# A weighted one-hot built in two wide VectorE passes through PSUM instead of four per-tile passes

### Which function is being tuned?

```python
ef = jnp.concatenate([x[source], x[target]], axis=1)
h = jax.nn.leaky_relu(layer_norm(ef @ w1 + b1, g1, be1), 0.2)
h = jax.nn.leaky_relu(layer_norm(h @ w2 + b2, g2, be2), 0.2)
h = h * edge_attr[:, None]
out = jax.ops.segment_sum(h, target, num_segments=N)
x = _layernorm(x + out, axis=-1)
```

### Which lines change?

The four passes, each a comparison and a multiplication for one tile with operands per partition, become one comparison over all four tiles and one multiplication over all four. The comparison reads the row of node numbers from PSUM, repeats it for the tiles, and writes its result into free columns of the same PSUM bank. It stands between the second norm's scaling and the normalisation of group k-2. The multiplication stands where the four passes stood, reads PSUM and writes `seg`. Between the two VectorE waits on a semaphore that the comparison raises.

```diff
         iota_ps = ps_t[1][:, 0:W]
+        hot_ps = ps_t[1][:, W:W + T * W].rearrange("p (t w) -> p t w", t=T)
...
                     if norm2:
                         dve_scale_shift2(ps_h[g5.buf], rstd[:, b, 1, :]).then_inc(u_ready[g5.place], 1)
+                    if norm2:
+                        rel = dst_rel[:].rearrange("p s k t -> p (s k t)")[:, bass.ds(r * (K * T) + (k - 5) * T, T)]
+                        nc.vector.tensor_tensor(hot_ps, iota_ps.unsqueeze(1).to_broadcast([P, T, W]),
+                                                rel.unsqueeze(2).to_broadcast([P, T, W]),
+                                                ALU.is_equal).then_inc(onehot_ready[g5.place], 1)
                     if norm1:
                         dve_normalise(g2_.buf, ps_c[g2_.buf], rstd[:, b, 0, :]).then_inc(cn_ready[g2_.place], 1)
...
                     if norm2:
-                        for t in range(T):
-                            tile = bass.ds(r * (K * T) + (k - 5) * T + t, 1)
-                            nc.vector.tensor_scalar(seg[:, g5.place, t, :], iota_ps,
-                                                    dst_rel[:].rearrange("p s k t -> p (s k t)")[:, tile],
-                                                    ew_all[:, tile], ALU.is_equal, ALU.mult)
+                        dve.wait_ge(onehot_ready[g5.place], g5.count)
+                        weight = ew_all[:, bass.ds(r * (K * T) + (k - 5) * T, T)]
+                        nc.vector.tensor_tensor(seg[:, g5.place, :, :], hot_ps,
+                                                weight.unsqueeze(2).to_broadcast([P, T, W]), ALU.mult)
                         dve.wait_ge(low_ready[g5.place], g5.count)
                         dve_leaky2(g5.place).then_inc(y_ready[g5.place], 1)
```

### What does the profiler show before the change?

One profiled execution on the slowest core, in us unless ns is written; L12 is line 12 of the kernel. 1 busy time (PEld: TensorE's weight loads), 2 busy tenths in 40 slices (PEclk: granted clock), 3 DMA queues, 4 the chain that ended last, 5 costly groups with the idle time before them and its releaser, 6 DMA issues.

```text
span 1084.4 us, 23961 instructions
## 1 busy us (share of the span) xinstructions
PE 831.2 (77%) x5674; PEld 659.0 (61%) x5674; DVE 934.9 (86%) x2819; ACT 758.3 (70%) x3843; POOL 750.7 (69%) x812
## 2 busy tenths in 40 slices
PE   4557888888877777777777777777778777777775
PEld 4545666666666665666656566666666656666565
DVE  3655899999998898889889888888988898898886
ACT  2436688778877777776767777777777767777665
POOL 2176777777777777777777777777777777777710
PEclk9767899999999999999999999999999999999988
DMA  7674333333333333333323333333333333333204
GB/s 187 179 204 123 87 91 88 89 89 87 80 87 88 79 86 89 82 82 89 88 76 89 89 81 84 89 85 80 89 87 81 86 87 87 80 87 89 54 16 119
DMA packets 110781, 100.59 MB, mean 93 GB/s; under 512 B 57614, under 2 KB 85771, under 8 KB 110712
## 3 DMA queue, kind: packets, MB, share of 16 engines
q0 software_dynamic: 25184, 51.63, 19.4%
q1 hardware_dynamic: 85504, 48.33, 16.7%
q10 hardware_dynamic: 72, 0.40, 0.2%
HBM read 88.25 MB, written 11.63 MB: 92 GB/s over the span
## 4 chain that ended last, share of the span: by engine, by line
POOL 63%; issue 23%; SPq 3%; DVE 3%; PE 3%; DMA 1%; ACT 1%; POOLq 1%; DVEq 0%; ACTq 0%
POOL a_src L526 63%; SPq L390 1%; SPq L400 1%; PE ps_h L729 1%; DMA dst_table<-tab_dst 1%; ACT x_all L695 1%; PE ps_c L729 0%; SPq L468 0%; DVE tab_rest L901 0%; POOLq L539 0%; DVE tab_dst L907 0%; PE ps_c L857 0%; DVE ps_t L362 0%; DMA src_table<-tab_src 0%; DMA a_src<-src_table,idx_slot 0%
## 5 line engine op out<-in xcount | busy, mean ns | idle before, releaser
L526 POOL DMA_INDIRECT a_src<-src_table,idx_slot x784 | 743.8, 949 | 285.3 <-issue 279.5
L322 ACT ACTIVATE junk<-ps_c 128x128 bf16<-128x128 f32 x784 | 206.4, 278 | 243.9 <-PE ps_c L809 242.7
L339 PE MATMUL ps_c<-a_src,ident 128*128 128x512 f32 x392 | 217.4, 637 | 124.7 <-DMA a_src<-src_table,idx_slot 118.4
L362 DVE SCALAR_TENSOR_TENSOR ps_t<-ps_h,rstd,beta_bc 128x128 f32<-128x128 f32 x784 | 220.8, 349 | 0.1
L349 PEld LDWEIGHTS ps_h<-mid,z 128*128 128x128 f32 x1568 | 210.5, 195 | 7.7
L1048 DVE TENSOR_SCALAR seg<-ps_t,dst_rel,ew_all 128x64 f32<-128x64 f32 x784 | 213.3, 332 | 0.0
L322 ACT ACTIVATE junk<-ps_h 128x128 bf16<-128x128 f32 x784 | 211.5, 316 | 0.0
L349 PE MATMUL ps_h<-mid,z 128*128 128x128 f32 x1568 | 211.2, 279 | 0.0
L821 PE MATMUL ps_o<-seg,y 128*128 128x64 f32 x1568 | 207.9, 276 | 3.0 <-DVE y L367 3.0
L322 ACT ACTIVATION_READ_ACCUMULATOR junk<-ps_h 128x1 f32 x784 | 194.8, 250 | 0.0
L821 PEld LDWEIGHTS ps_o<-seg,y 128*128 128x128 f32 x1568 | 191.2, 192 | 3.5 <-DVE y L367 3.5
(11 more groups left out here) (143 smaller groups left out, 564.8 us busy)
## 6 DMA issues: line engine op xcount, KB each, us to landing
dst_bc<-dst_dram SPq DMA_DIRECT2D x98, 252.0 KB
a_src<-src_table,idx_slot POOLq DMA_INDIRECT x784
win<-dst_table SPq DMA_DIRECT2D x196, 31.5 KB
dst_table<-tab_dst SPq DMA_DIRECT2D x12, 384.0 KB, 2.9
src_table<-tab_src SPq DMA_DIRECT2D x12, 256.0 KB, 3.3
out<-x_all SPq DMA_DIRECT2D x12, 256.0 KB, 2.4
x_all<-in_x SPq DMA_DIRECT2D x3, 768.0 KB, 11.3
idx_slot<-src_idx SPq DMA_DIRECT2D x98, 4.0 KB
```

What stands on the lines that cost most here:

```text
L322: ins = nc.scalar.activation(junk[:, which, junk_buf, t, :], bank[:, t, :], ACT.Square, accum_out=sums[:, t:t + 1])
L339: nc.tensor.matmul(bank[:], ident[:], a_src[:, slot, :, :], start=True, stop=True)
L362: ins = nc.vector.scalar_tensor_tensor(ps_u[:, t, :], bank[:, t, :], rstds[:, t:t + 1], beta2_bc[:], op0=ALU.mult, op1=ALU.add)
L526: nc.gpsimd.indirect_dma_start(out=dest, out_offset=None, in_=table, in_offset=bass.IndirectOffsetOnAxis(ap=index, axis=0)).then_inc(done, 16)
```

### How fast was the old version?

| what | value |
|---|---|
| median of 3 runs | 1086.1 us (1084.5 to 1087.68) |
| profiled execution | 1086.18 us, span 1084.4 us |
| TensorE busy | 831.2 us (77%) |
| VectorE (DVE) busy | 934.9 us (86%) |
| ScalarE (ACT) busy | 758.3 us (70%) |
| GpSimd (POOL) busy | 750.7 us (69%) |
| chain that ended last | POOL 63%, issue 23%, all else 3% or less each |
| `seg` passes, line 1048 | 213.3 us busy, 784 instructions |

### What did the forecast say?

The prediction took GpSimd's gathers, about 5.0 us per group, to bound the kernel, with only the drain after the last gather able to move. It summed 1086.1 - 0.6 = 1085.5 us, range 1083.0 to 1088.5 us.

### Did it help?

The edit cost 2.5% of the run time.

The changed kernel takes 1113.3 us (median of 4 runs, 1113.26 to 1113.79) against 1086.0 us: a ratio of 1.0252, with a 95% interval from 1.0234 to 1.027. It is 27 us slower, and the predicted range ended at 1088.5 us. Its profiled execution has a span of 1111.4 us.

A forecast was written before the change was run, and what follows sets the result against it.

The forecast's parts named there:

- GpSimd sets the pace, and the last gather still lands where it does now: Edge-group loop: GpSimd's four indirect gathers per group set a step of about 5.0 us; the last gather stays at 1035.7 us.
- The working of the 5.0 us: GpSimd's gather time plus issue idle, 743.8 + 279.5 us over 784 gathers, taken as about 5.0 us per group.
- Only the drain after the last gather can move, by about 1 us: After the last gather, some five steps hold these passes, so at most 5 x 0.19 = 1 us is won.
- VectorE's slack and TensorE's 0.93 us of wait take up the later cn: In the loop VectorE's wait grows from 0.66 to about 0.85 us; cn's 0.45 us delay fits TensorE's 0.93 us.
- The pair of passes costs 0.90 us, and VectorE gains 0.19 us in a group: On VectorE, two 256-element passes cost 0.90 us against 1.09 us for the four old ones, gaining about 0.19 us per group.
- The strongest way to a slower kernel is that the passes disturb the gathers: On GpSimd, one more gather per group loses 0.055 us, adding 11 us, 1097 us; chance 0.05 for slower by over 0.3%.

### Why was the prediction wrong?

**The main cause.** The change made TensorE's clock fall to 1.2 GHz again and again. VectorE's step for one group, from one z (the first leaky ReLU) to the next, became 0.35 us lighter where it is shortest (3.88 instead of 4.23 us), and the comparison, 0.33 us, went into a loop of waits that spans two steps: VectorE's normalised rows cn and z, TensorE's products, ScalarE's sums of squares and std, and VectorE again. A lighter VectorE step does not shorten the pair of steps in that loop: it makes one step short and the next one long, 3.88 and 5.3 to 5.6 us. (With the comparison early, a pair took 9.38 us on average between 150 and 235 us with the four old passes, and 9.33 us with the one wide multiplication in their place.) In the long step TensorE waited 1.67 and 1.81 us for z ahead of the first fall. The granted clock then fell 42 times between 150 and 1030 us, to a mean of 0.91 between 400 and 1000 us. With the same VectorE code and 1.1 us of unused matmuls put into that wait, the clock stayed at 1.00 there and the kernel took 1084.6 us, 0.9997 of the kernel before. That run shows that the 27 us are the falls.

**What they cost.** The gathers ask for 5.0 us a step. Call the lag of a group the time from its last gather to its z. In the run with the unused matmuls a pair of steps took 9.36 us on average between 150 and 235 us, enough to catch up, and the lag ended at 14 us. In the changed kernel a pair took 9.33 us there, and up to the first fall at 240 us the lag had shrunk from 38 to 23 us. With the falls a pair took 10.24 us on average over the next 150 steps, 5.12 us a step, and so the lag grew to 41 us. In the kernel before it was 14 us at the end. The difference is the loss.

**GpSimd sets the pace, and the last gather still lands where it does now.** The second half held: 743.8 us of gathers in both kernels, the last issued at 1035.6 us against 1035.7 us. The first half did not: GpSimd held 63% of the chain that ended last before, and none of it in the changed kernel. The working of the 5.0 us did not fit its numbers: 743.8 + 279.5 us over 784 gathers are 5.2 us for a group, as the idle time ahead of the first gather, which starts at 48.7 us, is in them. From the first to the last gather it is 5.04 us a group.

**Only the drain after the last gather can move, by about 1 us.** This is the step that failed: the last z came 26.6 us later, with the gathers where they were. The prediction took the engines behind the gathers as faster than 5.0 us a step throughout, and it had no term for TensorE's clock, which it left at full speed without saying so. It also left out that in the kernel before these engines are behind by 38 us at first and catch up only at about 310 us. With eight slots of groups between them, they can fall 41 us behind without holding back a single gather, and all of it is paid at the end.

**VectorE's slack and TensorE's 0.93 us of wait take up the later cn.** The prediction compared each wait with one step of one engine, in the stretch where the engines have caught up. The loop goes through three engines and two steps. In that stretch of the kernel before TensorE is also idle for about 2 us in a pair of steps (it is busy for 472.5 of 600 us), but mostly for the gathers and in several parts; there the clock did not fall.

**The pair of passes costs 0.90 us, and VectorE gains 0.19 us in a group.** Mis-sized, in the direction of a larger gain: 0.67 us from start to start against 1.01 us for the four, a gain of 0.34 us. The Trainium skill, VectorE: DVE Perf Modes, section "The TRN2 errata", gives 120 cycles plus one for each element where no faster mode applies, at 0.96 GHz, for such a pass from PSUM to SBUF. As an estimate that is 0.39 us for 256 elements; the trace has 0.415 us for the multiplication, which is such a pass. The gain was real, and it belongs to the harmful part: with the comparison left out and only the multiplication in the place of the four passes, a still lighter step (short step 3.60 us), the clock fell 62 times and the kernel took 1107.8 us, a ratio of 1.0198.

**The strongest way to a slower kernel is that the passes disturb the gathers.** It did not happen: 949 ns for a gather in both.

**The early comparison alone.** With the comparison early and the four old passes put back the kernel took 1086.1 us, a ratio of 1.0015, and with both wide passes where the four had stood 1084.5 us, a ratio of 0.9997. So neither the 0.33 us in the loop alone (short step 4.55 us) nor two late passes alone (4.10 us) brings falls; the two together do. That the place of the comparison is the whole cause, a first theory, is refuted by the run without a comparison, in which the falls came too.

What stays open is what in the long step decides on a fall. A single wait of 1.49 us occurs in the kernel before at 1028.9 us, with the clock at full speed until 1045.7 us, and the runs changed the lengths of both steps along with the wait. No run varied the wait alone.

### What carries over to other kernels?

Work taken from an engine that is not the bottleneck can still cost time. In a software pipeline whose loop of waits spans two steps it can make the short steps shorter and the long ones longer, and the engine that is idle in the long one can be TensorE. Before such a change, look not only at the slack but at where TensorE's idle time will be gathered together, and after it read the granted clock first. Where a deep buffer separates two stages, compare the lag of the second behind the first at the end, since a stage that is 2% too slow shows in no wait of the first.

### What did the runs show of the hardware?

- TensorE's clock fell to half 42 times in a loop in which its waits for z came back every second step, 1.67 and 1.81 us ahead of the first fall and 2.15 us at most, while TensorE was busy for 77% of the span. The Trainium skill, TensorE: Matmul & The Clock Gate, section "A second HAM failure mode: psum-queue depth-cycling", describes such an oscillation from short idle times between groups of matmuls; this case agrees, with 42 falls where the idle time came from a wait for VectorE.
- Unused matmuls in TensorE's idle time cost nothing here and kept the clock up: the changed kernel with 1.1 us of them in every second step had 83 us more of busy TensorE than the kernel before (914.2 against 831.2 us) and took 1084.6 us, 0.9997 of it.
- VectorE's passes of 256 fp32 elements with a broadcast operand took 422 ns from PSUM to PSUM and 415 ns from PSUM to SBUF: writing the one-hot to PSUM cost 7 ns. Where the multiplication waited for the comparison right ahead of it on VectorE, the engine was idle for 0.12 us, and the multiplication started 0.55 us after the comparison, while the next instruction otherwise starts 0.33 us after such a pass.
